# Two projections of a fused RWKV and FP4 kernel taken in high and low parts, with small moves in the order of three engines

## The chip, the cores and the metric

The kernel runs on one core of one Trainium2 chip. Its engines are TensorE (PE; PEld is its weight load), VectorE (DVE), ScalarE (ACT), GpSimd (POOL) and SyncE (SP, which issues most DMAs). The metric is the device time of one execution in microseconds (us).

## What is computed

The input x is 4 x 1024 x 256 (batch, time, channel) in float32. A layer norm is followed by two branches, and their sum is added to x.

```python
xn = layernorm(x)
# attention branch
dxa = shift(xn) - xn
lora_h = tanh((xn + dxa * miu_x) @ A_lora)            # 5 groups of 32
xx[f] = xn + dxa * (lambda_[f] + lora_h[f] @ B_lora[f])   # f = W, K, V, R, G
k, v, r = xx[K] @ Wk.T, xx[V] @ Wv.T, xx[R] @ Wr.T
g = silu(xx[G] @ Wg.T)
w = td_miu + tanh(xx[W] @ td_A) @ td_B
y = wkv6(r, k, v, w, u)          # linear attention with decay exp(-exp(w)), per head of 64
attention = groupnorm(y) * g @ Wo.T
# FFN branch: inputs and weights quantised in blocks of 16 to FP4 values
h = silu(fp4(xn) @ fp4(w_gate).T) * (fp4(xn) @ fp4(w_up).T)
out = x + attention + fp4(h) @ fp4(w_down).T
```

## The kernel before

Time is cut into 8 chunks ("steps") of 128 positions, and a step holds all four batches (512 columns). Every engine runs its own queue in an order written out by hand, with semaphores between them. A step has two parts. `front(step)` transposes and shifts the normalised rows, makes the LoRA input, the five mixes `xx` and the projections K, V, R and G, and between these it finishes the chunk before (output of its attention, its FFN units 4 to 7). `levels(step)` runs the recurrence as seven levels (`level(step, 0)` to `6`), each a set of small matmuls followed by a `rescale` on VectorE, with FFN units 0 to 3 between them. Step 0 has no chunk before it, and quantises the FFN weights instead (`weight_norm`, `weight_abs`, `weight_round`, `scale_weights`).

A mix goes through three engines: TensorE multiplies the LoRA part into PSUM (`mix`), VectorE's `stream` (L1039) forms (lambda + mix) * dx, GpSimd's `add_x` (L1354) adds xn, and TensorE projects it. All projections are float32 matmuls. V (L563) has the 128 x 128 mixes as weights and moves 256 columns, 8 matmuls in a step; K, R and G (`project`, L339) have the projection's weights and move 512 columns, 4 matmuls each. A float32 matmul stands in the trace as two records. The FFN's gate and up products (L348) are done in another way: input and weights are split into a high part, rounded to `float32r`, and a low part that is the rest, and three products (high by high, high by low, low by high) are added in PSUM. Such a term is one record.

What stands around the change in `front`, engine by engine:

- TensorE: mix R, V, the output projection of the chunk before (L447, which waits for `gated` and for `stream` R), mix G, gate and up of unit 7, R (which waits for `add_attention`), G, then the transposes of the quantised input (`head_transposes_q`, L321), then level 0 (L417), the bonus products (L611) and level 1.
- ScalarE: the two exponentials of the decay (`ee`, then `dt`, L844), `affine` (L780), `head_abs` (L760), `silu` of unit 6 (L742), `head_xn`, and the copies of V (L860, L861), `silu` 7, the copy of R (L869).
- VectorE: `head_norm`, `head_stats`, `decay_tree` (seven dependent products, L1089), `gated` (L1165), `add_down`, `ffn_product` 6 (L1054), `stream` R, `head_round` (L956, L958), `add_attention` (L1173), `stream` G, `ffn_product` 7.
- GpSimd: `add_x` V, `head_rstd` (L1328, L1330, which waits for `head_stats`), `add_x` R, `head_scale` (L1335, which waits for `head_round`), `add_x` G.

Of the kernel before, what the change touches and what calls it, by code (L numbers as in the profile page):

```python
# [26 lines left out]
P = 128  # L27
# [87 lines left out]
def build(nc, x, vecs, w_lora, b_lora, td_a, td_b, w_proj, w_gu, w_dn, ident, masks, head_ones, out):  # L115
    with ExitStack() as ctx:
# [7 lines left out]
        vec = sb("vec", [P, VECS])  # L124
        wproj = sb("wproj", [P, 5, HALVES, C])
        walora = sb("walora", [P, HALVES, P + HS])
# [39 lines left out]
        vlow = sb("vlow", [P, HBS, 2, HS])  # L166
        ktok = sb("ktok", [P, HALVES * B, P])
        state = sb("state", [P, HALVES * B, P])
        yy = sb("yy", [P, B, C])
# [37 lines left out]
        s_k6, s_xnt, s_lh, s_xqt, s_tdh, s_dec = sem("s_k6"), sem("s_xnt"), sem("s_lh"), sem("s_xqt"), sem("s_tdh"), sem("s_dec")  # L207
        s_k, s_v, s_r, s_g, s_ktok, s_z0 = sem("s_k"), sem("s_v"), sem("s_r"), sem("s_g"), sem("s_ktok"), sem("s_z0")
        s_sg, s_hxt, s_wev, s_keep = sem("s_sg"), sem("s_hxt"), sem("s_wev"), sem("s_keep")
# [8 lines left out]
        s_pinit, s_dx, s_xx, s_rk, s_vb = sem("s_pinit"), sem("s_dx"), sem("s_xx"), sem("s_rk"), sem("s_vb")  # L218
        s_lnr, s_yn, s_xq, s_hx, s_wsc = sem("s_lnr"), sem("s_yn"), sem("s_xq"), sem("s_hx"), sem("s_wsc")
        dve_own, act_own, pool_own = sem("dve_own"), sem("act_own"), sem("pool_own")  # L220
        dve_did, act_did, pool_did = Count(), Count(), Count()
# [3 lines left out]
        EARLY_LOADS = 4  # L225
        CONST_LOADS = 14
        GU_EARLY = -(-2 * PIECE // C)
# [34 lines left out]
        def _(sp):  # L262
# [22 lines left out]
            for th in range(2):  # L285
                sp.dma_start(wtdb[th * TD_R:(th + 1) * TD_R, :], td_b).then_inc(s_const, 16)
            sp.dma_start(wproj[:].rearrange("p w h c -> p (w h) c"), w_proj.rearrange("(w p) c -> p w c", p=P)).then_inc(s_const, 16)
            sp.dma_start(consts[:, 0:2 * HALVES], head_ones).then_inc(s_raw, 16)
# [12 lines left out]
        def _(pe):  # L301
# [140 lines left out]
            def output_projection(step):  # L442

                pe.wait_ge(s_z, through(step))
                for b in range(B):
                    for k in range(HALVES):
                        mm = pe.matmul(pair[1][:, b * C:(b + 1) * C], zz[:, k, b * L:(b + 1) * L], wproj[:, 4, k, :],  # L447
                                       start=(k == 0), stop=(k == HALVES - 1))
                mm.then_inc(s_omm, 1)
# [22 lines left out]
            def front(step, tail=True):  # L472
# [23 lines left out]
                for k in range(HALVES):  # L496
                    pe.matmul(pair[0][:, 0:N], walora[:, k, 0:P], xmt[:, k, :], start=(k == 0), stop=(k == HALVES - 1))  # L497
                for k in range(HALVES):
# [48 lines left out]
                if tail:  # L547
# [4 lines left out]
                    down(prev, 2)  # L552
                pe.wait_ge(s_dec, through(step))
                mix(R_MIX, pair[1])
# [3 lines left out]
                else:  # L558
                    pe.wait_ge(s_k, through(step))
                pe.wait_ge(s_xx, before(step, 5) + 3)  # L560
                for b in range(B):
                    for k in range(HALVES):
                        mm = pe.matmul(pair[0][:, b * C:(b + 1) * C], xx[:, V_MIX, k, b * L:(b + 1) * L], wproj[:, 1, k, :],  # L563
                                       start=(k == 0), stop=(k == HALVES - 1))
                mm.then_inc(s_vmm, 1)
# [9 lines left out]
                else:  # L575
                    pe.wait_ge(s_mix, before(step, 5) + 4)
                pe.wait_ge(s_xx, before(step, 5) + 4)
                project(pair[1], 2, R_MIX).then_inc(s_rmm, 1)
                pe.wait_ge(s_mix, before(step, 5) + 5)
                pe.wait_ge(s_xx, before(step, 5) + 5)  # L580
                project(pair[0], 3, G_MIX).then_inc(s_gmm, 1)
                head_transposes_q(step)

# [18 lines left out]
            def levels(step, more=True, tail=True):  # L602

                level(step, 0)

                if tail:
                    pe.wait_ge(s_hxt, through(step - 1, 4) - 1)
                for hb in range(HBS):
                    c0 = 2 * (hb // B)
                    for t in (slice(0, HS), slice(HS, L)):  # L610
                        mm = pe.matmul(ft[t, hb * HS:(hb + 1) * HS], rk[:, hb, t], consts[:, c0:c0 + HS], start=True, stop=True)  # L611
                mm.then_inc(s_bonmm, 1)
# [38 lines left out]
        def _(act):  # L651
# [119 lines left out]
            def both(ap):  # L771
                return ap.rearrange("p (h n) -> p h n", h=HALVES)

            def affine(step):

                act.wait_ge(s_tyn, through(step))
                if later(step):
                    act.wait_ge(s_omm, before(step))
                for h in range(HALVES):
                    ins = act.activation(zz[:, h, :], pair[0][:, h * N:(h + 1) * N], ACT.Identity,  # L780
                                         bias=vec[:, BETA + h:BETA + h + 1], scale=vec[:, GAMMA + h:GAMMA + h + 1])
                    if h == 0:
                        ins.then_inc(act_own, act_did.one())
                ins.then_inc(s_z0, 1)

            def front(step, tail=True):
# [18 lines left out]
                if not tail:  # L805
                    weight_abs(1)
                    weight_abs(2)
                act.wait_ge(s_lora, through(step))
# [4 lines left out]
                act.activation(lh[0:HS, 2], pair[0][HS:P, 0:N], ACT.Tanh).then_inc(act_own, act_did.one())  # L813
                act.activation(lh[0:HS, 1, 0:N // 2], pair[0][0:HS, N:N + N // 2], ACT.Tanh).then_inc(act_own, act_did.one())
                act.activation(lh[0:HS, 1, N // 2:N], pair[0][HS:P, N:N + N // 2], ACT.Tanh).then_inc(s_lh, 1)
# [22 lines left out]
                for h in range(HALVES):  # L838
                    act.activation(ee[:, h, :].rearrange("p (t n) -> p t n", t=2), pair[1][:].rearrange("p (t h n) -> p h t n", t=2, h=HALVES)[:, h], ACT.Exp,
                                   bias=vec[:, TD_MIU + h:TD_MIU + h + 1]).then_inc(act_own, act_did.one())  # L840
                if tail:
                    hidden(prev, 2)
                act.wait_ge(act_own, act_did.total())
                act.activation(dt[:, 0:HBS * L], ee[:].rearrange("p h n -> p (h n)"), ACT.Exp, scale=-1.0).then_inc(s_dec, 1)  # L844
                if not tail:
                    weight_copy(2)
                    weight_abs(4)
                    head_abs(step)
                if tail:
                    affine(prev)  # L850
                    head_abs(step)
# [8 lines left out]
                act.copy(vlow[0:HS], pair[0][0:HS].rearrange("p (n q j) -> p n q j", q=2, j=HS)).then_inc(act_own, act_did.one())  # L860
                act.copy(vv[:], pair[0][:].rearrange("p (n q j) -> p n q j", q=2, j=HS)).then_inc(s_v, 1)  # L861
                if not tail:
                    weight_abs(5)
# [76 lines left out]
        def _(v):  # L940
# [80 lines left out]
            def shift_mix(step):  # L1021
                v.wait_ge(s_dx, through(step))
                if later(step):
                    v.wait_ge(s_lora, before(step))
                for h in range(HALVES):
# [149 lines left out]
            def add_state(step):  # L1175
# [9 lines left out]
                ins.then_inc(s_state, 1)  # L1185

            def products(step):
                v.wait_ge(s_r, through(step))
# [5 lines left out]
            def first_front(step):  # L1194
                weight_norm(0)
                weight_norm(1)
                weight_round(0)
                weight_round(1)
                v.wait_ge(s_early, 16 * EARLY_LOADS)
                shift_mix(step)  # L1200
                weight_norm(2)
                weight_norm(3)
# [15 lines left out]
                head_round(step)  # L1218
                weight_norm(5)
                stream(step, G_MIX, 4, pair[0])  # L1220
                decay_tree(step)
# [3 lines left out]
            def front(step):  # L1225
# [23 lines left out]
                stream(step, R_MIX, 3, pair[1])  # L1249
                head_round(step)  # L1250
                add_attention(prev)
                stream(step, G_MIX, 4, pair[0])
# [72 lines left out]
        def _(pool):  # L1325
# [67 lines left out]
            def front(step):  # L1393
# [9 lines left out]
                if step + 1 < CHUNKS:  # L1403
                    head_rstd(step + 1)
                add_x(step, R_MIX, 3)
                head_scale(step)
# [84 lines left out]
```

## Time and profile before

| what | value |
|---|---|
| time, median of 3 runs | 670.21 us (668.93 to 670.26) |
| the profiled execution, its own time | 672.22 us |
| span of the profiled execution | 670.4 us |
| mean granted TensorE clock | 0.985 of full speed |
| instructions | 16571 |

The span runs from the first to the last instruction of the profiled execution, and 1.8 us of its own time lie outside it. Busy time is a share of the span; a busy TensorE need not be at its peak. The granted clock is one of two levels, 1.2 or 2.4 GHz, and a mean between them means that part of the stretch ran at each.

### The profile page before, as it was taken

The page shows a single profiled execution, that of the slowest core. Times are in us where ns is not written, and L with a number is a line of the kernel's source. Part 1 is how long each engine was busy: PE and PEld are TensorE (multiplying, and loading weights), DVE is VectorE, ACT ScalarE, POOL GpSimd, SP SyncE. Part 2 cuts the span into 40 slices and gives each one's busy share as a digit, 9 for nine tenths or more (in the row PEclk, how much of TensorE's full clock was granted, in tenths as well). Part 3 has the DMA queues.
Part 4 walks back from the last instruction along what each step waited for, and adds up shares of the span by engine and source line. Part 5 has one row for each costly group of instructions (what it writes and reads, how often), then busy time and mean ns, then how long its engine had stood idle before and what let it go on. Part 6 is the DMA issues. An engine that isn't in the chain of part 4 may idle for free.

```text
span 670.4 us, 16571 instructions
## 1 busy us (share of the span) xinstructions
PE 620.8 (93%) x7034; PEld 458.9 (68%) x7034; DVE 559.5 (83%) x919; ACT 315.1 (47%) x578; POOL 270.9 (40%) x160
## 2 busy tenths in 40 slices
PE   1576999999999999999999999999999999999987
PEld 0233687668857787668857688667867688677975
DVE  5799688988889778987889779987889788887793
ACT  3233275632737355542827346542737236542621
POOL 3355035641275215741274314750365313840151
PEclk9998899999999999999999999999999999999998
DMA  8100000010000200020000100010000000000000
GB/s 286 65 0 0 3 3 1 0 56 11 3 1 0 57 11 2 1 55 12 2 0 1 57 11 1 1 55 12 3 0 1 25 12 1 1 23 3 11 0 31
DMA packets 13689, 13.75 MB, mean 21 GB/s; under 512 B 1648, under 2 KB 13360, under 8 KB 13616
## 3 DMA queue, kind: packets, MB, share of 16 engines
q1 hardware_dynamic: 12784, 12.42, 5.8%
q8 instruction: 55, 0.90, 0.6%
q10 hardware_dynamic: 832, 0.27, 0.2%
q14 instruction: 18, 0.15, 0.1%
HBM read 8.50 MB, written 4.19 MB: 19 GB/s over the span
## 4 chain that ended last, share of the span: by engine, by line
PE 76%; DVE 9%; POOL 7%; issue 5%; ACT 1%; DMA 1%; POOLq 0%; DVEq 0%; ACTq 0%
PE gu L348 16%; PE pair L339 12%; PE ft L381 9%; PE pair L417 7%; PE pair L447 4%; PE pair L563 4%; PE pair L328 4%; PE ft L374 3%; POOL xx L1354 3%; PE pair L497 3%; PE pair L459 2%; PE pair L468 2%; DVE rk_all L1105 2%; DVE xx L1039 2%; PE pair L308 1%
## 5 line engine op out<-in xcount | busy, mean ns | idle before, releaser
L1360 POOL TENSOR_TENSOR raw<-hv,hsc 128x704 f32<-128x704 f32 x32 | 45.4, 1418 | 145.5 <-DVE hv L958 145.5
L381 PE MATMUL ft<-wdn,raw 128*128 128x256 f32 (+1 forms) x384 | 95.9, 391 | 1.5 <-ACT raw L769 0.9
L339 PE MATMUL pair<-xx,wproj 128*128 128x512 f32 x192 | 90.6, 623 | 7.0 <-POOL xx L1354 7.0
L1354 POOL TENSOR_TENSOR xx<-xx,xnt 128x1024 f32<-128x1024 f32 x32 | 78.1, 2441 | 40.6 <-DVE xx L1039 40.6
L348 PE MATMUL gu<-wgu_hi,xqt_hi 128*128 128x352 f32 x256 | 89.6, 350 | 1.8 <-DVE hv L1054 1.7
L381 PEld LDWEIGHTS ft<-wdn,raw 128*128 128x128 f32 (+1 forms) x384 | 68.5, 189 | 25.1 <-issue 10.6
L348 PE MATMUL gu<-wgu_hi,xqt_lo 128*128 128x352 f32 x256 | 82.6, 323 | 0.0
L348 PE MATMUL gu<-wgu_lo,xqt_hi 128*128 128x352 f32 x256 | 82.5, 322 | 0.0
L1105 DVE TENSOR_TENSOR rk_all<-rk_all,dt 128x1024 f32<-128x1024 f32 x48 | 58.9, 1227 | 26.4 <-PE pair L417 26.1
L339 PEld LDWEIGHTS pair<-xx,wproj 128*128 128x128 f32 x192 | 37.1, 199 | 55.6 <-issue 48.1
L742 ACT ACTIVATE sg<-gu 128x352 f32<-128x352 f32 x64 | 29.7, 465 | 87.0 <-PE gu L348 85.5
L1039 DVE SCALAR_TENSOR_TENSOR xx<-pair,vec,dxt 128x512 f32<-128x512 f32 x80 | 55.3, 741 | 5.0 <-PE pair L328 5.0
L417 PEld LDWEIGHTS pair<-rk_all 64*64 64x64 f32 x3072 | 49.3, 134 | 14.1 <-issue 9.3
L417 PE MATMUL pair<-rk_all 64*64 64x32 f32 x3072 | 54.5, 220 | 3.7 <-DVE rk_all L1105 3.4
L348 PEld LDWEIGHTS gu<-wgu_hi,xqt_hi 128*128 128x128 f32 x256 | 48.0, 188 | 12.3 <-issue 8.6
L1423 POOL TENSOR_TENSOR raw<-vv,bon 128x1024 f32<-128x1024 f32 x8 | 15.2, 1904 | 97.4 <-DVE rk_all L1105 97.4
L1054 DVE TENSOR_TENSOR hv<-gu,sg 128x352 f32<-128x352 f32 x64 | 33.1, 518 | 18.9 <-ACT sg L742 12.6
L348 PEld LDWEIGHTS gu<-wgu_lo,xqt_hi 128*128 128x128 f32 x256 | 48.2, 188 | 0.0
L348 PEld LDWEIGHTS gu<-wgu_hi,xqt_lo 128*128 128x128 f32 x256 | 48.1, 188 | 0.0
L956 DVE SCALAR_TENSOR_TENSOR hv<-hmg,hv 128x704 f32<-128x704 bf16 x32 | 37.1, 1160 | 7.8 <-ACT hmg L750 7.7
L328 PE MATMUL pair<-lh,wblora 32*128 32x512 f32 x160 | 36.8, 657 | 5.4 <-ACT vv L861 2.0
L1370 POOL TENSOR_TENSOR gns<-gns,expo 128x16 f32<-128x16 f32 x8 | 23.3, 2911 | 42.0 <-DVE gns L988 42.0
(152 smaller groups left out, 1261.0 us busy)
## 6 DMA issues: line engine op xcount, KB each, us to landing
xl<-in_x SPq DMA_DIRECT2D x8, 512.0 KB, 4.5
out<-raw SPq DMA_DIRECT2D x8, 384.0 KB, 5.0
wproj<-in_w_proj SPq DMA_DIRECT2D x1, 1280.0 KB, 6.5
out<-raw SPq DMA_DIRECT2D x8, 128.0 KB, 1.7
raw<-in_w_gu SPq DMA_DIRECT2D x1, 768.0 KB, 5.9
raw<-in_w_dn SPq DMA_DIRECT2D x1, 704.0 KB, 6.5
raw<-in_w_gu SPq DMA_DIRECT2D x1, 640.0 KB, 7.6
wblora<-in_b_lora SPq DMA_DIRECT2D x10, 32.0 KB, 5.5
```

What stands on the lines that cost most here:

```text
L328: return pe.matmul(to[:, h * N:(h + 1) * N], wblora[rows, t, h * P:(h + 1) * P], lh[rows, t, :], start=True, stop=True)
L339: mm = pe.matmul(to[:, h * N:(h + 1) * N], wproj[:, w, k, h * P:(h + 1) * P], xx[:, f, k, :], start=(k == 0), stop=(k == HALVES - 1))
L348: mm = pe.matmul(gu[:, part * 512:part * 512 + HI], xs[:, k, b * L:(b + 1) * L], ws[:, k, c0:c0 + HI], start=(n == 0), stop=(n == len(term ...
L381: mm = pe.matmul(dn, hxt[0:w, t, :], wdn[0:w, t, :], start=(t == 0), stop=(t == KT - 1))
L417: mm = pe.matmul(to[half, c0:c0 + HS // 2].rearrange("p (n m) -> p n m", m=m), kk[rows, hb, half], odd, start=True, stop=True)
L742: act.activation(sg[:, u % 2, :], gu[:, 0:HI], ACT.Silu).then_inc(s_sg, 1)
L956: v.scalar_tensor_tensor(blocks, binade, FLAT, blocks, ALU.max, ALU.add).then_inc(dve_own, dve_did.one())
L1039: ins = v.scalar_tensor_tensor(xx[:, f, h, :], src[:, h * N:(h + 1) * N], lam, dxt[:, h, :], ALU.add, ALU.mult)
L1054: v.tensor_tensor(hidden_blocks(u), blocked(gu[:, 512:512 + HI]), blocked(sg[:, u % 2, :]), ALU.mult).then_inc(s_hm, 1)
L1105: v.tensor_tensor(odd_even, odd_even, bcast(over, m), ALU.mult).then_inc(s_up, 1)
L1354: pool.tensor_tensor(x3, x3, xnt0, ALU.add).then_inc(s_xx, 1)
L1360: pool.tensor_tensor(blocked(hx[:, b % 2, :]), row_blocks(b), bcast(hsc[:, b % 2, 0, :], BLOCK), ALU.mult).then_inc(s_hx, 1)
```

## The change

V and R are taken in three terms of high and low parts, as the FFN's products are. Their weights have a high copy `wvr` (ScalarE) and a low rest `wvr_lo` (GpSimd), made once in step 0. In every step ScalarE makes the high part of mix V (`v_high`), GpSimd its low part (`v_low`), ScalarE the high part of mix R (`r_high`) and VectorE its low part (`r_low`); both mixes use the same two buffers `xx_hi` and `xx_lo`. The weights' DMA is cut into three. Besides, `head_transposes_q` goes behind level 0, the bonus products move 16 columns in place of 64, the LoRA product signals after its first half, mix R waits for `ee` alone, and in step 0 `weight_round(1)` goes behind `shift_mix`.

```diff
         # TensorE, front
                 for k in range(HALVES):
-                    pe.matmul(pair[0][:, 0:N], walora[:, k, 0:P], xmt[:, k, :], start=(k == 0), stop=(k == HALVES - 1))
+                    mm = pe.matmul(pair[0][:, 0:N], walora[:, k, 0:P], xmt[:, k, :], start=(k == 0), stop=(k == HALVES - 1))
+                mm.then_inc(s_lora, 1)
...
-                pe.wait_ge(s_dec, through(step))
+                pe.wait_ge(s_ee, through(step, 2))
                 mix(R_MIX, pair[1])
...
-                pe.wait_ge(s_xx, before(step, 5) + 3)
+                if not tail:
+                    pe.wait_ge(s_wvrlo, 1)
+                pe.wait_ge(s_vhi, through(step))
+                pe.wait_ge(s_vlo, through(step))
                 for b in range(B):
-                    for k in range(HALVES):
-                        mm = pe.matmul(pair[0][:, b * C:(b + 1) * C], xx[:, V_MIX, k, b * L:(b + 1) * L], wproj[:, 1, k, :],
-                                       start=(k == 0), stop=(k == HALVES - 1))
+                    at = slice(b * L, (b + 1) * L)
+                    terms = [(k, xs, ws) for k in range(HALVES) for xs, ws in ((xx_hi, wvr[:, 0]), (xx_hi, wvr_lo[:, 0]), (xx_lo, wvr[:, 0]))]
+                    for n, (k, xs, ws) in enumerate(terms):
+                        mm = pe.matmul(pair[0][:, b * C:(b + 1) * C], xs[:, k, at], ws[:, k, :], start=(n == 0), stop=(n == len(terms) - 1))
                 mm.then_inc(s_vmm, 1)
...
-                pe.wait_ge(s_xx, before(step, 5) + 4)
-                project(pair[1], 2, R_MIX).then_inc(s_rmm, 1)
+                pe.wait_ge(s_rhi, through(step))
+                pe.wait_ge(s_rlo, through(step))
+                for h in range(HALVES):
+                    out_c = slice(h * P, (h + 1) * P)
+                    terms = [(k, xs, ws) for k in range(HALVES) for xs, ws in ((xx_hi, wvr[:, 1]), (xx_hi, wvr_lo[:, 1]), (xx_lo, wvr[:, 1]))]
+                    for n, (k, xs, ws) in enumerate(terms):
+                        mm = pe.matmul(pair[1][:, h * N:(h + 1) * N], ws[:, k, out_c], xs[:, k, :], start=(n == 0), stop=(n == len(terms) - 1))
+                mm.then_inc(s_rmm, 1)
...
-                head_transposes_q(step)
         # TensorE, levels
                 level(step, 0)
+                head_transposes_q(step)
...
-                        mm = pe.matmul(ft[t, hb * HS:(hb + 1) * HS], rk[:, hb, t], consts[:, c0:c0 + HS], start=True, stop=True)
+                        mm = pe.matmul(ft[t, hb * HS:hb * HS + BLOCK], rk[:, hb, t], consts[:, c0:c0 + BLOCK], start=True, stop=True)
         # ScalarE
+            def v_high(step):
+                act.wait_ge(s_xx, before(step, 5) + 3)
+                if later(step):
+                    act.wait_ge(s_rmm, before(step))
+                act.copy(xx_hi[:], xx[:, V_MIX]).then_inc(s_vhi, 1)
+            def r_high(step):
+                act.wait_ge(s_xx, before(step, 5) + 4)
+                act.wait_ge(s_vmm, through(step))
+                act.copy(xx_hi[:], xx[:, R_MIX]).then_inc(s_rhi, 1)
...
                 if not tail:
                     weight_abs(1)
+                    act.wait_ge(s_const, 16 * CONST_LOADS)
+                    act.copy(wvr[:], wvr_raw).then_inc(s_wvr, 1)
                     weight_abs(2)
...
                     weight_abs(4)
+                    v_high(step)
                     head_abs(step)
                 if tail:
+                    v_high(step)
                     affine(prev)
                     head_abs(step)
...
                 act.copy(vv[:], pair[0][:].rearrange("p (n q j) -> p n q j", q=2, j=HS)).then_inc(s_v, 1)
+                r_high(step)
         # VectorE
+            def r_low(step):
+                v.wait_ge(s_rhi, through(step))
+                v.wait_ge(s_vmm, through(step))
+                v.tensor_tensor(xx_lo[:], xx[:, R_MIX], xx_hi[:].bitcast(F32), ALU.subtract).then_inc(s_rlo, 1)
...
                 weight_round(0)
-                weight_round(1)
                 v.wait_ge(s_early, 16 * EARLY_LOADS)
                 shift_mix(step)
+                weight_round(1)
...
                 stream(step, R_MIX, 3, pair[1])
                 head_round(step)
+                r_low(step)
                 add_attention(prev)
         # GpSimd
+            def v_low(step):
+                pool.wait_ge(s_vhi, through(step))
+                pool.tensor_tensor(xx_lo[:], xx[:, V_MIX], xx_hi[:].bitcast(F32), ALU.subtract).then_inc(s_vlo, 1)
...
                 scale_weights(1)
+                pool.wait_ge(s_wvr, 1)
+                pool.tensor_tensor(wvr_lo[:], wvr_raw, wvr[:].bitcast(F32), ALU.subtract).then_inc(s_wvrlo, 1)
                 scale_weights(2)
...
                 add_x(step, V_MIX, 2)
                 if step + 1 < CHUNKS:
                     head_rstd(step + 1)
+                v_low(step)
                 add_x(step, R_MIX, 3)
```

## Rows read from the trace of the kernel before

**Rows 1.** The page's first part: busy us, share of the span, instructions.
```profile
PE 620.8 (93%) x7034; PEld 458.9 (68%) x7034; DVE 559.5 (83%) x919; ACT 315.1 (47%) x578; POOL 270.9 (40%) x160
```
**Rows 2.** Chain that ended last, in order of time: start us, us, what.
```profile
285.24 3.65 PE pair L563 x16
...
361.67 3.65 PE pair L563 x16
```
**Rows 3.** Timeline of PE, one step: start, us, line, tiles, count [idle before].
```profile
285.17 3.72 PE L563 MATMUL pair<-wproj,xx 128*128 128x256 f32 x16
288.73 3.62 PE L447 MATMUL pair<-wproj,xmt 128*128 128x256 f32 x16
...
293.60 0.32 PE L348 MATMUL gu<-wgu_lo,xqt_hi 128*128 128x352 f32 x1
...
295.20 0.32 PE L348 MATMUL gu<-wgu_hi,xqt_lo 128*128 128x352 f32 x1
295.36 7.03 PE L339 MATMUL pair<-xx,wproj 128*128 128x512 f32 x16
302.23 1.04 PE L321 MATMUL gu<-consts,xv 128*128 128x128 f32 x8
303.19 1.14 PE L417 MATMUL pair<-rk_all 64*64 64x32 f32 x64
...
305.75 1.13 PE L417 MATMUL pair<-rk_all 64*64 64x32 f32 x64 [0.34 <-DVE rk_all L1105]
```
**Rows 4.** Timeline of POOL, the same step.
```profile
284.13 0.20 POOL L1330 TENSOR_TENSOR lns<-lns 128x4 f32<-128x4 f32 x1
288.15 3.09 POOL L1354 TENSOR_TENSOR xx<-xx,xnt 128x1024 f32<-128x1024 f32 x1 [3.82 <-DVE xx L1039]
292.40 1.94 POOL L1335 TENSOR_TENSOR xv<-xv,xsc 128x1024 f32<-128x1024 f32 x1 [1.16 <-DVE xv L958]
295.00 2.17 POOL L1354 TENSOR_TENSOR xx<-xx,xnt 128x1024 f32<-128x1024 f32 x1 [0.66 <-DVE xx L1039]
```
**Rows 5.** Timeline of DVE, the same step.
```profile
284.77 1.22 DVE L1165 TENSOR_TENSOR xmt<-xmt,gg 128x1024 f32<-128x1024 f32 x1
...
286.24 0.52 DVE L1054 TENSOR_TENSOR hv<-gu,sg 128x352 f32<-128x352 f32 x1
286.68 1.40 DVE L1039 SCALAR_TENSOR_TENSOR xx<-pair,vec,dxt 128x512 f32<-128x512 f32 x2
287.99 1.21 DVE L956 SCALAR_TENSOR_TENSOR xv<-xmg,xv 128x1024 f32<-128x1024 bf16 x1
289.24 3.08 DVE L958 SCALAR_TENSOR_TENSOR xv<-xmg,xv 128x1024 f32<-128x1024 bf16 x1
...
293.52 1.40 DVE L1039 SCALAR_TENSOR_TENSOR xx<-pair,vec,dxt 128x512 f32<-128x512 f32 x2
```
**Rows 6.** Timeline of ACT, the same step.
```profile
281.83 1.44 ACT L780 ACTIVATE xmt<-pair,vec 128x512 f32<-128x512 f32 x2
...
285.53 0.46 ACT L742 ACTIVATE sg<-gu 128x352 f32<-128x352 f32 x1
```
**Rows 7.** Groups by form, SBUF copies of ACT: busy us, mean ns.
```profile
L698 ACT COPY far<-near 64x1024 f32<-64x1024 f32 x8 | 8.3, 1042 | 0.3
```
**Rows 8.** Timeline of DVE, 284.3 to 284.7 us: the tree's last three products.
```profile
284.25 0.60 DVE L1089 TENSOR_TENSOR dt<-dt 128x32 f32<-128x32 f32 x3
```
**Rows 9.** Line L1089, all its products: ns min/median/max.
```profile
L1089 DVE TENSOR_TENSOR dt<-dt x56: 166/224/2276, 63.2 to 589.9; 128x512 f32<-128x512 f32 x8, 128x256 f32<-128x256 f32 x8, 128x128 f32<-128x128 f32 x8, 128x64 f32<-128x64 f32 x8
```
**Rows 10.** Who waited for whom: us in total, times, longest.
```profile
PEld pair L328 <- ACT lh L815: 3.6, 8, 2.0
```
**Rows 11.** Step 0: timelines of DVE and of PE.
```profile
19.97 2.53 DVE L1026 SCALAR_TENSOR_TENSOR xmt<-dxt,vec,xnt 128x512 f32<-128x512 f32 x2
...
66.03 6.68 PE L339 MATMUL pair<-xx,wproj 128*128 128x512 f32 x8 [3.10 <-POOL xx L1354]
```

More of the change, by code:

```diff
@@ L124, in build @@
         vec = sb("vec", [P, VECS])
-        wproj = sb("wproj", [P, 5, HALVES, C])
+        wproj = sb("wproj", [P, 3, HALVES, C])
+        wvr = sb("wvr", [P, 2, HALVES, C], F32R)
+        wvr_lo = sb("wvr_lo", [P, 2, HALVES, C], F32R)
+        xx_hi = sb("xx_hi", [P, HALVES, N], F32R)
+        xx_lo = sb("xx_lo", [P, HALVES, N], F32R)
         walora = sb("walora", [P, HALVES, P + HS])
@@ L167, in build @@
         ktok = sb("ktok", [P, HALVES * B, P])
+        wvr_raw = ktok[:].rearrange("p n i -> p (n i)").rearrange("p (w h c) -> p w h c", w=2, h=HALVES)
         state = sb("state", [P, HALVES * B, P])
@@ L207, in build @@
         s_k6, s_xnt, s_lh, s_xqt, s_tdh, s_dec = sem("s_k6"), sem("s_xnt"), sem("s_lh"), sem("s_xqt"), sem("s_tdh"), sem("s_dec")
-        s_k, s_v, s_r, s_g, s_ktok, s_z0 = sem("s_k"), sem("s_v"), sem("s_r"), sem("s_g"), sem("s_ktok"), sem("s_z0")
+        s_ee, s_k, s_v, s_r, s_g, s_ktok, s_z0 = sem("s_ee"), sem("s_k"), sem("s_v"), sem("s_r"), sem("s_g"), sem("s_ktok"), sem("s_z0")
         s_sg, s_hxt, s_wev, s_keep = sem("s_sg"), sem("s_hxt"), sem("s_wev"), sem("s_keep")
@@ L219, in build @@
         s_lnr, s_yn, s_xq, s_hx, s_wsc = sem("s_lnr"), sem("s_yn"), sem("s_xq"), sem("s_hx"), sem("s_wsc")
+        s_wvr, s_wvrlo, s_vhi, s_vlo, s_rhi, s_rlo = sem("s_wvr"), sem("s_wvrlo"), sem("s_vhi"), sem("s_vlo"), sem("s_rhi"), sem("s_rlo")
         dve_own, act_own, pool_own = sem("dve_own"), sem("act_own"), sem("pool_own")
@@ L225, in build @@
         EARLY_LOADS = 4
-        CONST_LOADS = 14
+        CONST_LOADS = 16
         GU_EARLY = -(-2 * PIECE // C)
@@ L286, in _ @@
                 sp.dma_start(wtdb[th * TD_R:(th + 1) * TD_R, :], td_b).then_inc(s_const, 16)
-            sp.dma_start(wproj[:].rearrange("p w h c -> p (w h) c"), w_proj.rearrange("(w p) c -> p w c", p=P)).then_inc(s_const, 16)
+            proj_rows = w_proj.rearrange("(w p) c -> p w c", p=P)
+            sp.dma_start(wvr_raw.rearrange("p w h c -> p (w h) c"), proj_rows[:, 2:6]).then_inc(s_const, 16)
+            sp.dma_start(wproj[:, 0], proj_rows[:, 0:2]).then_inc(s_const, 16)
+            sp.dma_start(wproj[:, 1:3].rearrange("p w h c -> p (w h) c"), proj_rows[:, 6:10]).then_inc(s_const, 16)
             sp.dma_start(consts[:, 0:2 * HALVES], head_ones).then_inc(s_raw, 16)
@@ L446, in output_projection @@
                     for k in range(HALVES):
-                        mm = pe.matmul(pair[1][:, b * C:(b + 1) * C], zz[:, k, b * L:(b + 1) * L], wproj[:, 4, k, :],
+                        mm = pe.matmul(pair[1][:, b * C:(b + 1) * C], zz[:, k, b * L:(b + 1) * L], wproj[:, 2, k, :],
                                        start=(k == 0), stop=(k == HALVES - 1))
@@ L576, in front @@
                     pe.wait_ge(s_mix, before(step, 5) + 4)
-                pe.wait_ge(s_xx, before(step, 5) + 4)
-                project(pair[1], 2, R_MIX).then_inc(s_rmm, 1)
+                pe.wait_ge(s_rhi, through(step))
[6 more added lines that the diff above has]
+                mm.then_inc(s_rmm, 1)
                 pe.wait_ge(s_mix, before(step, 5) + 5)
                 pe.wait_ge(s_xx, before(step, 5) + 5)
-                project(pair[0], 3, G_MIX).then_inc(s_gmm, 1)
-                head_transposes_q(step)
+                project(pair[0], 1, G_MIX).then_inc(s_gmm, 1)
             def finish(step):
@@ L806, in front @@
                     weight_abs(1)
+                    act.wait_ge(s_const, 16 * CONST_LOADS)
+                    act.copy(wvr[:], wvr_raw).then_inc(s_wvr, 1)
                     weight_abs(2)
-                act.wait_ge(s_lora, through(step))
+                act.wait_ge(s_lora, before(step, 2) + 1)
                 if later(step):
@@ L813, in front @@
                 act.activation(lh[0:HS, 2], pair[0][HS:P, 0:N], ACT.Tanh).then_inc(act_own, act_did.one())
+                act.wait_ge(s_lora, through(step, 2))
                 act.activation(lh[0:HS, 1, 0:N // 2], pair[0][0:HS, N:N + N // 2], ACT.Tanh).then_inc(act_own, act_did.one())
@@ L839, in front @@
                     act.activation(ee[:, h, :].rearrange("p (t n) -> p t n", t=2), pair[1][:].rearrange("p (t h n) -> p h t n", t=2, h=HALVES)[:, h], ACT.Exp,
-                                   bias=vec[:, TD_MIU + h:TD_MIU + h + 1]).then_inc(act_own, act_did.one())
+                                   bias=vec[:, TD_MIU + h:TD_MIU + h + 1]).then_inc(s_ee, 1)
                 if tail:
                     hidden(prev, 2)
-                act.wait_ge(act_own, act_did.total())
+                act.wait_ge(s_ee, through(step, 2))
                 act.activation(dt[:, 0:HBS * L], ee[:].rearrange("p h n -> p (h n)"), ACT.Exp, scale=-1.0).then_inc(s_dec, 1)
@@ L1023, in shift_mix @@
                 if later(step):
-                    v.wait_ge(s_lora, before(step))
+                    v.wait_ge(s_lora, before(step, 2))
                 for h in range(HALVES):
@@ L1250, in front @@
                 head_round(step)
+                r_low(step)
                 add_attention(prev)
@@ L1404, in front @@
                     head_rstd(step + 1)
+                v_low(step)
                 add_x(step, R_MIX, 3)
```

## The prediction

> **What bounds the kernel now.** I read the page's first part, then the chain of waits, then the timelines of the four engines for one step. TensorE is busy for 93% of the span and VectorE for 83% [rows 1], so TensorE looks like the only bound. The chain shows that V of one step and V of the next lie 76.43 us apart [rows 2]; seven such steps (1 to 7), and step 0 with its weights, make the span. Inside a step TensorE runs from V to level 0 without a gap [rows 3]: V takes 285.17 to 288.73, 3.56 us; R and G together 295.36 to 302.23, so 3.43 each, and G starts at 298.79. The reader should see, next, how near VectorE and GpSimd are behind it. G needs the mix G that GpSimd finishes at 295.00 + 2.17 = 297.17 [rows 4], only 1.6 us before G starts. That mix hangs on `stream` G (293.52), which stands at the end of a VectorE queue without gaps worth naming from `gated` (284.77) on [rows 5]. So TensorE leads a second chain by 1.6 us per step. All times below are on the clock of this step before the change.
>
> **The terms on TensorE.** A one-pass term of 352 columns starts 0.16 us after the one before it (293.60 to 295.20, ten of them) [rows 3]. V gets 24 terms of 256 columns in place of 8 float32 products. Each lies between the 128-column transposes (302.23 to 303.19, eight, 0.12 us each) and that 0.16, so V costs 2.9 to 3.8 us; I take 2.9, as columns by clock would put 256 near the low end. R gets 12 terms of 512 columns, between half of a float32 record (0.21) and 0.16 x 512/352 = 0.23: 2.6 to 2.8, I take 2.7. The saving is 0.7 each if nothing else ends last, and V's could be -0.3.
>
> **What V now waits for.** `v_high` is a ScalarE copy of 1024 columns out of SBUF; the nearest is the 1.04 us copy [rows 7]. It goes ahead of `affine` (281.83) [rows 6], so it ends near 282.9. `v_low` comes behind `head_rstd`, whose last product ends at 284.33, and is a GpSimd pass of two 1024-column inputs, 1.94 us when undisturbed [rows 4]. V can start at about 286.4, 1.2 us later than now. The float32 V needed none of this.
>
> **Who pays for `v_low`.** In the rows, GpSimd and VectorE passes with two SBUF inputs don't run together. `head_round`'s two passes have the same operands, and take 1.21 and 3.08 us [rows 5]: GpSimd's `add_x` R, asked for at 288.15, lasts 3.09 because it begins only when the first pass is over (289.2 + 1.9 = 291.1), and the second pass finishes 1.1 us behind that [rows 4, 5]. The decay tree shows it too: its products take 0.22 us in the median and 2.28 at most [rows 9]. `v_low` becomes ready at 284.33, while the last three products of the tree run, each waiting for the one before (284.25, 0.2 us each) [rows 8]. It slips into the gap behind the first and holds the other two, and `gated` behind them, from 284.45 to 286.35: 1.9 us on VectorE's queue. Behind `gated` stand `ffn_product` 6, `stream` R, `head_round`, `add_attention` and `stream` G, and for these wait the output projection, R and G. If they ran side by side, this would cost nothing here; what is left is then `silu` 6, pushed from 285.53 to 286.57 [rows 6], so `ffn_product` 6 at 287.0 in place of 286.24 [rows 5]: 0.8. I take 1.9.
>
> The Trainium skill's page "SBUF — State Buffer", section "Who interferes with whom", says that a VectorE instruction with two SBUF inputs contends with a GpSimd instruction that reads SBUF, and that whichever issues first has the shared pair for its whole length. It speaks against this change, which adds two such instructions to a step; by it this place costs 1.9 us, without it 0.8. The trace agrees, with the 3.08 us above.
>
> **`r_low` on VectorE.** It stands between `head_round` and `add_attention`, has the form of `gated` (two SBUF inputs, 1024 columns, 1.22 us) [rows 5], and lies on the second chain: 1.2 us if it starts at once. It needs `r_high`, which waits for `add_x` R. That one ends at 291.24, `head_round` at 292.32 [rows 4, 5], and both move together: 1.08 us, against 1.04 for the copy and two hand-overs between engines of some 0.05 to 0.08 (`head_round`'s end to `head_scale`'s start at 292.40 is 0.08). So `r_low` and GpSimd's `head_scale` ask for the same port within about 0.02 us. If VectorE is first, `head_scale` loses time that it has; if GpSimd is first, `r_low` stands for its 1.94 us. So 1.2 or 3.1, with no row that decides; I take 1.2, the undisturbed length, and keep 3.1 for the range.
>
> **The sum on a step with a chunk before it.** The second chain gets 1.9 + 1.2 = 3.1 later and had 1.6 to spare: G starts 1.5 later. TensorE itself is no longer the bound there: V ends at 286.4 + 2.9 = 289.3, and the output projection then waits for `stream` R (288.08 + 1.9 = 290.0); mix G, unit 7 and R follow, and R ends 0.7 us before mix G is there. So the price of V's and R's terms drops out of the sum.
>
> The small moves give something back. The LoRA signal frees mix W and K of a wait of 3.6 us in total, 2.0 of it once in step 0, so 0.2 in each other step [rows 10]. Behind level 0 the transposes fill the 0.34 that TensorE idles before level 1 [rows 3]; the gain is 0 to 0.3, and more only from the shorter bonus products, which level 1's `rescale` bounds. I take 0.3. Waiting for `ee` alone gives nothing here, as mix R runs just ahead of V (285.17), long past the exponentials [rows 3, 6]. Net: 1.5 - 0.2 - 0.3 = 1.0 us per step, 7.0 over seven.
>
> **Step 0.** VectorE reaches `shift_mix` (19.97) earlier, as `weight_round(1)` goes behind it, by up to 2.5 us, the length of that pass [rows 11]. Against it stand `wvr_lo` and `v_low` on GpSimd (1.9 each, partly hidden) and `r_low` (1.2) ahead of the mix G for which G already waits 3.1 us there; G then takes 6.68, which is near twice 3.43, the lower clock level [rows 11, 3]. The two extra DMA issues land before anything reads them. I put it at 0, from -2.5 to +3.
>
> **The total.** The profiled execution has 672.2 us (1.8 outside its span); with 7.0 more it is 679.2. It stands 2.0 above the median of the runs shown, 670.2, so on their scale the forecast is 677 us.
>
> **The rivals.**
>
> - *GpSimd wins the port at `r_low` too.* Then `add_attention` and with it R and mix G come another 1.9 us later: 2.9 per step, 20.3 in all, 690 us. For it: the tie above. Against it: nothing but the 0.02 us. It decides when `r_high` takes over some 1.05 us.
> - *The port does not hold VectorE at `v_low`.* The chain gets 0.8 + 1.2 later, G 0.4 later, less 0.5: -0.1 per step, 669.5 us, no change that can be told. Against it: the 3.08 us pass [rows 5].
> - *Faster: the second chain hides its additions.* This is the other side, and it hangs on one thing: that the additions to the chain up to mix G stay below its slack of 1.6 us, so that TensorE remains the bound. Then V starts 1.2 late, V saves 0.7, R 0.7, the moves 0.5: 0.7 per step, 665 us; if V did not wait either, 1.9 per step, 657 us. For it: TensorE's 93% against VectorE's 83% [rows 1]. Against it: `r_low` alone takes 1.2 of the 1.6, and `silu` 6 is 0.8 late.
> - *The terms are no shorter.* At 0.16 us each V would take 3.8 us; by the sum above that is hidden until 290.0, so the time stays 677.
>
> **How the numbers follow.** The forecast (677 us) gets 0.42, the lost port 0.23, no hold at `v_low` 0.15, the faster case 0.20. The forecast's own range, with step 0's -2.5 to +3 and 0.3 either way per step, is 673 to 682. For 8 in 10 it has to reach up to the second case and down to the faster one: 665 to 691. A change of under 0.2% (1.3 us) can't be told from none. Slower: 0.42 + 0.23 and a little of the third, 0.67. Within 0.2%: 0.11, most of the third. Faster: 0.22, the last and the third's remainder.
>
> **What would show it.** TensorE idle ahead of V, waiting for GpSimd's `xx_lo`, by about 1.2 us a step; V's terms 0.12 us apart, R's 0.22. The last products of the decay tree, or `gated`, drawn out by about 1.9 us. `r_low` at 1.2 us (forecast) or near 3.1 (the first rival), and G waiting for `add_x` G by some 0.9. The step 77.4 us long, not 76.43. The prediction is wrong if `v_low` and the tree run side by side, if TensorE shows no gap ahead of G, or if step 0 moves by more than 3 us.

## The result, and the profile after

The changed kernel takes 682.34 us (median of 4 runs, 682.16 to 682.79), the kernel before, timed beside it, 669.57 (4 runs, 665.96 to 670.26). The ratio, estimated from all these runs, is 1.021, with an interval of 1.0179 to 1.0241: slower, by 12.8 us between the medians. The forecast of 677 us had the right sign and the right mechanism, and was 5 us short. The profiled execution after has 682.49 us, with a span of 680.6 at a mean granted clock of 0.969 of full speed. Before, it had a span of 670.4 at 0.985.

The first part of the page after, then the line of the page's fourth part that shares the chain that ended last among the engines, first before, then after:

```profile
PE 617.8 (91%) x7130; PEld 468.4 (69%) x7130; DVE 588.4 (86%) x927; ACT 333.4 (49%) x595; POOL 298.1 (44%) x169
...
PE 76%; DVE 9%; POOL 7%; issue 5%; ACT 1%; DMA 1%; POOLq 0%; DVEq 0%; ACTq 0%
...
PE 57%; DVE 26%; POOL 8%; issue 6%; ACT 2%; DMA 1%; POOLq 0%; DVEq 0%; ACTq 0%
```

TensorE has 3.0 us less work than in [rows 1] in a span 10.2 us longer, and VectorE has 28.9 us more. A good quarter of the chain now runs on VectorE, against 9% before. The price was therefore paid in waits of TensorE, and the length of a step shows where. These are the LoRA products (start us, us) at the head of steps 4 and 5 in the chain of the kernel after:

```profile
341.50 1.91 PE pair L506 x4
...
419.51 1.91 PE pair L506 x4
```

A step takes 78.01 us, against the 76.43 of [rows 2]: 1.58 more, where the forecast had 1.0. From the LoRA product of step 1 to that of step 7 the six periods give 9.7 us. Step 0 is 0.55 shorter, and the last step with the finish is 1.1 longer. That makes 10.2, the difference of the two spans.

The chain of the same step of the kernel after, from the decay tree to G, says what sets this length (start us, us, what):

```profile
365.08 0.20 DVE dt L1126
...
365.31 2.22 DVE dt L1126
...
367.55 0.07 DVE dt L1126
...
367.63 1.22 DVE xmt L1202
...
378.96 2.20 POOL xx L1398
381.16 0.14 issue
381.29 1.10 PE pair L348 x2
```

Two of the tree's last three products, each 0.2 us and less in [rows 8], are as they were; the middle one stands for 2.22 us. The timeline of GpSimd in that step shows what ran meanwhile:

```profile
364.95 0.20 POOL L1374 TENSOR_TENSOR lns<-lns 128x4 f32<-128x4 f32 x1
365.10 2.38 POOL L1402 TENSOR_TENSOR xx_lo<-xx,xx_hi 128x1024 fp32r<-128x1024 f32 x1
...
375.26 2.98 POOL L1379 TENSOR_TENSOR xv<-xv,xsc 128x1024 f32<-128x1024 f32 x1 [1.17 <-DVE xv L995]
378.96 2.19 POOL L1398 TENSOR_TENSOR xx<-xx,xnt 128x1024 f32<-128x1024 f32 x1 [0.72 <-DVE xx L1076]
```

`v_low` (L1402) begins at 365.10, as one small product of the tree runs, and ends at 367.48. The next product ends 0.04 later. VectorE's timeline shows the rest of the queue, with ScalarE's line of `r_high` behind it:

```profile
363.31 4.40 DVE L1126 TENSOR_TENSOR dt<-dt 128x512 f32<-128x512 f32 x7
367.63 1.22 DVE L1202 TENSOR_TENSOR xmt<-xmt,gg 128x1024 f32<-128x1024 f32 x1
...
375.20 1.23 DVE L1227 TENSOR_TENSOR xx_lo<-xx,xx_hi 128x1024 fp32r<-128x1024 f32 x1
...
377.48 1.40 DVE L1076 SCALAR_TENSOR_TENSOR xx<-pair,vec,dxt 128x512 f32<-128x512 f32 x2
```

```profile
374.12 1.05 ACT L803 CAST xx_hi<-xx 128x1024 fp32r<-128x1024 f32 x1 [1.43 <-POOL xx L1398]
```

And TensorE's (in brackets: idle before, and what ended it):

```profile
367.63 0.35 PE L578 MATMUL pair<-wvr,xx_hi 128*128 128x256 f32 x1 [1.57 <-POOL xx_lo L1402]
...
370.46 0.28 PE L578 MATMUL pair<-wvr,xx_lo 128*128 128x256 f32 x1
370.99 0.48 PE L456 MATMUL pair<-wproj,xmt 128*128 128x256 f32 x1 [0.25 <-DVE xx L1076]
...
377.72 0.40 PE L597 MATMUL pair<-xx_hi,wvr 128*128 128x512 f32 x1
...
380.27 0.39 PE L597 MATMUL pair<-xx_lo,wvr 128*128 128x512 f32 x1
381.29 3.67 PE L348 MATMUL pair<-xx,wproj 128*128 128x512 f32 x8 [0.64 <-POOL xx L1398]
```

To compare with before, take `head_rstd`'s last product as zero (284.13 in [rows 4], 364.95 after); it starts 23.47 us behind the step's LoRA product before and 23.45 after, so nothing has shifted up to there. Then `gated` starts 2.04 later than in [rows 5], and `stream` G 3.14 later. Mix G is ready 3.16 later. R starts 1.54 later than the 295.36 of [rows 3], and G 1.68 later than 298.79. In this step TensorE idles in front of V, the output projection and G, where it had no gap.

That is so in steps 4 to 7. In steps 1 to 3 the chain takes another way, here in step 3:

```profile
287.09 2.34 POOL xx_lo L1402
...
289.56 4.60 PE pair L578 x24
...
303.53 3.43 PE pair L348 x8
```

V waits for `v_low` there too, but then most of its terms run at the lower clock level (see the last section). From V's start to level 0 TensorE has no gap, and it ends last, though by little: these steps take 78.05 to 78.10 us. The queue of VectorE is as late as in step 4 (`stream` G starts 9.86 us behind V's first term in step 3 and 9.85 in step 4), so at the upper level it would set the length here as well.

### The profile page after: what moved, and what is told of

It reads as the page before. It is cut to its first block, busy times and chain, and to the rows that moved or that the text cites. A ratio compares the mean times of both kernels' runs of the same rounds, so it can differ in the third digit from the quotient of the medians.

```text
span 680.6 us, 16823 instructions
## 1 busy us (share of the span) xinstructions
PE 617.8 (91%) x7130; PEld 468.4 (69%) x7130; DVE 588.4 (86%) x927; ACT 333.4 (49%) x595; POOL 298.1 (44%) x169
## 4 chain that ended last, share of the span: by engine, by line
PE 57%; DVE 26%; POOL 8%; issue 6%; ACT 2%; DMA 1%; POOLq 0%; DVEq 0%; ACTq 0%
PE gu L357 13%; PE ft L390 9%; PE pair L426 7%; PE pair L348 5%; DVE xx L1076 3%; PE ft L383 3%; DVE xv L989 2%; DVE dt L1126 2%; DVE xv L995 2%; PE pair L456 2%; PE pair L578 2%; PE pair L597 2%; PE pair L506 2%; PE pair L468 2%; PE pair L477 2%
## 5 line engine op out<-in xcount | busy, mean ns | idle before, releaser
L1142 DVE TENSOR_TENSOR rk_all<-rk_all,dt 128x1024 f32<-128x1024 f32 x48 | 60.9, 1269 | 20.5 <-PE pair L426 20.5
L348 PE MATMUL pair<-xx,wproj 128*128 128x512 f32 x128 | 60.2, 614 | 5.6 <-POOL xx L1398 5.6
L348 PEld LDWEIGHTS pair<-xx,wproj 128*128 128x128 f32 x128 | 24.0, 196 | 38.8 <-issue 38.3
```

The lines of the kernel that those rows point to most:

```text
L348: mm = pe.matmul(to[:, h * N:(h + 1) * N], wproj[:, w, k, h * P:(h + 1) * P], xx[:, f, k, :], start=(k == 0), stop=(k == HALVES - 1))
L1142: v.tensor_tensor(odd_even, odd_even, bcast(over, m), ALU.mult).then_inc(s_up, 1)
```

## The experiments

My theory: the loss is VectorE's queue, made longer by 2.0 us where `v_low` on GpSimd holds the tree, and by 1.2 where `r_low` runs, less the 1.6 that G had to spare. The rivals: TensorE's own waits for the new mixes set the length, or the moves that came with the change cost something. "Before" was timed beside every kernel, with medians of 668.87 for e1, e4, e5 and e6, of 668.77 for e2, e3 and e7, and of 671.25 for e8.

**e1: the moves alone**, with V and R in float32. Edit to the kernel before:

```diff
-                pe.wait_ge(s_dec, through(step))
+                pe.wait_ge(s_ee, through(step, 2))
                 mix(R_MIX, pair[1])
...
-                head_transposes_q(step)
...
                 level(step, 0)
+                head_transposes_q(step)
...
-                weight_round(1)
                 shift_mix(step)
+                weight_round(1)
```

with the early LoRA signal and the 16-column bonus products as in the change.

> All the small moves, and V and R in float32 as before. If the second chain (VectorE and GpSimd up to mix G) carries the loss, the moves alone give back what level 0 shows, 0.25 us a step over eight steps, and some 1 to 2 us in step 0: 666 us, 0.994 of before. If the moves are part of the loss, by the transposes behind level 0 or by the LoRA signal, the time is 670 us or more.

Measured 665.72 us (664.35 to 666.27), ratio 0.995 [0.9926, 0.9974]. The moves gain: little, but clear of 1. A step is 76.25 us (below, LoRA products of two steps in e1's chain), so they give 0.18 a step. Of the 3.2 us between the medians the later steps make some 1.2, so most of the gain is in step 0. In the profiled executions the LoRA product of step 1 starts at 102.52, against 107.83 before. Of these 5.3 us, 2.7 come from the earlier first LoRA product (19.81 in e1, 22.56 before); a part of the rest goes with the clock level in step 0, where V took 5.41 us before and 3.72 in e1. Executions of one kernel differ in their clock: those of before have means of 0.984 to 0.995.

```profile
331.28 1.91 PE pair L497 x4
...
407.55 1.91 PE pair L497 x4
```

**e2: V in float32**, R in three terms, with the moves. Edit to the changed kernel:

```diff
-                pe.wait_ge(s_vhi, through(step))
-                pe.wait_ge(s_vlo, through(step))
+                pe.wait_ge(s_xx, before(step, 5) + 3)
...
-                        mm = pe.matmul(pair[0][:, b * C:(b + 1) * C], xs[:, k, at], ws[:, k, :], start=(n == 0), stop=(n == len(terms) - 1))
+                        mm = pe.matmul(pair[0][:, b * C:(b + 1) * C], xx[:, V_MIX, k, b * L:(b + 1) * L], wv32[:, k, :],
+                                       start=(k == 0), stop=(k == HALVES - 1))
...
-                v_low(step)
```

Besides, V's float32 weights come by a DMA of their own, `v_high` goes, and `r_high` and `r_low` no longer wait for V.

> The change, with V in float32 as before (no high and low part of mix V) and R in three terms. Port theory: the low part of R adds 1.1 us to the second chain, which fits into its slack of 1.6, and R's terms give TensorE 0.7 less what G then waits for its mix, so 0.2 to 0.3 a step beside the 0.2 of the moves: steps of 76.0 us, 664 to 666 us in all. If VectorE's extra pass counts in full whatever the slack, the steps are 77.4 us and the time 674 us. If TensorE alone counted, all of R's 0.7 came back: steps of 75.5 us, 661 us.

Measured 664.01 us (663.05 to 665.92), ratio 0.9931 [0.9909, 0.9953]: the fastest version, though its interval overlaps that of e1. A step is 75.98 us. `r_low` alone fits into the 1.6 us that G had to spare. As R is 0.7 us shorter, G waits, but only 0.20 us (TensorE's timeline):

```profile
369.56 3.67 PE L350 MATMUL pair<-xx,wproj 128*128 128x512 f32 x8 [0.20 <-POOL xx L1396]
```

**e3: R in float32**, V in three terms, with the moves (R's weights by a DMA of their own):

```diff
-                pe.wait_ge(s_rhi, through(step))
-                pe.wait_ge(s_rlo, through(step))
+                pe.wait_ge(s_xx, before(step, 5) + 4)
...
-                        mm = pe.matmul(pair[1][:, h * N:(h + 1) * N], ws[:, k, out_c], xs[:, k, :], start=(n == 0), stop=(n == len(terms) - 1))
+                        mm = pe.matmul(pair[1][:, h * N:(h + 1) * N], wr32[:, k, h * P:(h + 1) * P], xx[:, R_MIX, k, :],
+                                       start=(k == 0), stop=(k == HALVES - 1))
...
-                r_high(step)
...
-                r_low(step)
```

> The change, with R in float32 as before (no high and low part of mix R) and V in three terms. Port theory: the 2.0 us hold stays, the output projection still waits for mix R, and the longer R of 3.4 us then ends last ahead of G: steps of 77.7 us, 678 us, hardly less than with both projections in terms. If the low part of R costs its 1.1 us beside the hold, its removal shows: steps of 77.0 us, 673 us.

Measured 681.54 us (680.83 to 682.37), ratio 1.0187 [1.0163, 1.0211]: 3.5 us above what I expected. e3's chain and its windows (of V's terms in steps 4 and 6: start:end, us, busy times, granted clock, DMA share, GB/s) show why:

```profile
418.51 1.91 PE pair L508 x4
...
497.05 1.91 PE pair L508 x4
574.84 1.91 PE pair L508 x4
```

```profile
366.00:370.40 4.40, 4.30 (x24) 4.20 (x24) 0.66 0.01 4
522.50:527.00 4.50, 3.11 (x24) 2.93 (x24) 1.00 0.02 4
```

Step 6 (from 497.05) is 77.79 us, near the expected 77.7, and V ran there at the upper level of the clock. In steps 1 to 5 the lower level held for V's first half and more, V took some 1.2 us longer, and they last 78.5 to 78.7. So V's three terms, without R's, lose nearly as much as the whole change does (1.0187 against 1.021), part of it by the clock.

**e4: `v_low` on VectorE**, between the tree and `gated`:

```diff
+            def v_low(step):
+                v.wait_ge(s_vhi, through(step))
+                v.tensor_tensor(xx_lo[:], xx[:, V_MIX], xx_hi[:].bitcast(F32), ALU.subtract).then_inc(s_vlo, 1)
...
                 decay_tree(step)
+                v_low(step)
                 gated(prev)
```

> The change, with the low part of mix V made on VectorE between the decay tree and the gate, not on GpSimd. Port theory: the tree is no longer held for 2.0 us, VectorE pays 1.1 for the subtraction in its place, so a step becomes 0.9 shorter, 6 to 7 us in all: 675 to 676 us, and the tree takes 2.4 us again, not 4.4. Rival, that TensorE's wait ahead of V is the loss: V starts only about 0.4 us earlier, so 3 us in all, 679 us. Rival, that VectorE's load counts and not the port: VectorE gets 1.1 us more work in each step, so 682 us or more.

Measured 677.85 us (675.38 to 680.74), ratio 1.0135 [1.0091, 1.0179]. In e4 VectorE's timeline has the tree at its old length, with the pass of 1.22 us behind it; TensorE's has G, which still waits for mix G:

```profile
361.76 2.37 DVE L1126 TENSOR_TENSOR dt<-dt 128x512 f32<-128x512 f32 x7
364.05 1.22 DVE L1226 TENSOR_TENSOR xx_lo<-xx,xx_hi 128x1024 fp32r<-128x1024 f32 x1
```

```profile
378.84 3.67 PE L348 MATMUL pair<-xx,wproj 128*128 128x512 f32 x8 [0.67 <-POOL xx L1404]
```

Five of its six steps from LoRA product to LoRA product take 77.09 us, 0.92 less than after: the hold of 2.04 has become a pass that delays `gated` by 1.13 (364.05 to 365.18). (Step 3, with 78.97, has V at the lower clock level.) The same pass costs less on the busier engine. The profiled execution, 675.66 us, is what the theory gave. Three of the six runs stood at 680.0 to 680.7, with a mean granted clock of 0.970 to 0.975 against 0.977 in the others. One step at the lower level costs 1.9 us here, but no trace shows how many such steps those runs had.

**e5: no low part of mix V** (`v_low` and the term that uses it are left out, so V lacks that part), and **e6: no low part of mix R** (likewise):

```diff
-                    terms = [(k, xs, ws) for k in range(HALVES) for xs, ws in ((xx_hi, wvr[:, 0]), (xx_hi, wvr_lo[:, 0]), (xx_lo, wvr[:, 0]))]
+                    terms = [(k, xs, ws) for k in range(HALVES) for xs, ws in ((xx_hi, wvr[:, 0]), (xx_hi, wvr_lo[:, 0]))]
...
-                v_low(step)
```

> The change, with the low part of mix V left out: V in two terms, no GpSimd pass for it. Port theory: the 2.0 us hold goes; what is left on the chain is the later silu 6 (0.8) and the low part of R (1.1) against a slack of 1.6, so a step is 0.2 to 0.3 longer than before: 670 to 672 us. If the low part of R is the larger share, 677 us or more.

> The change, with the low part of mix R left out: R in two terms, no VectorE pass for it. Port theory: the 2.0 us hold stays, 0.5 of it beyond the slack, with 0.16 for TensorE's gap ahead of G and 0.25 back from level 0: 0.4 a step, 672 us. Rival, that TensorE is the bound through its own waits: it gets back the four terms of 0.23 us, 0.9 a step, 676 us.

e5: 670.97 us (669.61 to 672.22), ratio 1.0027 [1.0005, 1.0049], steps of 76.68. e6: 674.03 us (673.07 to 676.11), ratio 1.0076 [1.0046, 1.0106], steps of 76.75 where V ran at the upper clock level and of 77.37 elsewhere. Each of the two passes, left out, gives back some 1.3 us a step. e5 is as expected. e6 stands between the 672 us of the theory and the 676 of its rival; where V ran at the upper level its step is 0.32 us above before, near the 0.4 expected, and G waits for mix G even then, so TensorE's own terms are not what ends last there:

```profile
299.44 3.67 PE L348 MATMUL pair<-xx,wproj 128*128 128x512 f32 x8 [0.33 <-POOL xx L1395]
```

In e5 VectorE's timeline has the tree at 2.36 us again, and the smaller item of the prediction comes to light: `ffn_product` 6 waits for a late `silu`.

```profile
357.83 2.36 DVE L1125 TENSOR_TENSOR dt<-dt 128x512 f32<-128x512 f32 x7
...
362.30 0.53 DVE L1090 TENSOR_TENSOR hv<-gu,sg 128x352 f32<-128x352 f32 x1 [0.64 <-ACT sg L761]
```

**e7: the same `v_low` on GpSimd, begun later**, once `gated` is over:

```diff
                 pool.wait_ge(s_vhi, through(step))
+                if tail:
+                    pool.wait_ge(s_z, through(step - 1))
                 pool.tensor_tensor(xx_lo[:], xx[:, V_MIX], xx_hi[:].bitcast(F32), ALU.subtract).then_inc(s_vlo, 1)
```

> The change, with the same GpSimd pass for the low part of mix V, but begun only when VectorE is through the decay tree and the gate. The work is the same, only its place in time differs. Port theory: the tree takes 2.4 us again, as nothing asks for the port beside it, and the 2.0 us move to TensorE: V waits about 3 us and R and G follow, so the time stays at 680 to 683 us. If the hold of the tree were the whole loss, the time would fall to that without the pass, 671 us; if the tree is slow for another reason, it stays at 4.4 us.

Measured 698.15 us (697.55 to 699.26), ratio 1.0439 [1.0417, 1.0461]: the hold of the tree goes as expected, the size was missed by 15 us. e7's timelines of VectorE and GpSimd, then of TensorE:

```profile
369.25 2.37 DVE L1126 TENSOR_TENSOR dt<-dt 128x512 f32<-128x512 f32 x7
...
372.90 2.35 POOL L1404 TENSOR_TENSOR xx_lo<-xx,xx_hi 128x1024 fp32r<-128x1024 f32 x1 [1.80 <-DVE xmt L1202]
```

```profile
375.40 0.55 PE L578 MATMUL pair<-wvr,xx_hi 128*128 128x256 f32 x1 [3.40 <-POOL xx_lo L1404]
...
380.64 0.60 PE L456 MATMUL pair<-wproj,xmt 128*128 128x256 f32 x2
```

With the same instruction on the same engine, the tree is 4.40 us long when `v_low` starts inside it and 2.37 when it starts behind it. But V now waits 3.40 us, and then, in this step, all its 24 terms run at the lower clock level, 0.21 apart: 5.2 us to the output projection in place of 3.4. `r_high` waits for V, as both mixes share `xx_hi`, and VectorE idles 3.90 us ahead of `r_low`. Steps take 80.7 to 80.8 us where all of V is at the lower level, and 79.8 to 79.9 where a part of it is. So e7 settles what makes the tree long, and its total says only that a later V costs more than the hold.

**e8: `r_low` behind `add_attention`:**

```diff
                 head_round(step)
-                r_low(step)
                 add_attention(prev)
+                r_low(step)
                 stream(step, G_MIX, 4, pair[0])
```

> The change, with the low part of mix R behind the attention's addition on VectorE, not ahead of it, so that GpSimd's scaling of the quantised input asks for the port first. Port theory: the scaling takes 1.9 us again, not 3.0, and the low part of R waits for it and is drawn out from 1.2 to about 2.1 us; stream G and with it G come 0.8 to 0.9 later in each of seven steps: steps of 78.9 us, 688 us. If the two don't exclude one another, VectorE's queue is as long as before and the time stays at 682 us.

Measured 686.14 us (685.87 to 687.14), ratio 1.0242 [1.0207, 1.0277], steps of 78.72. Timelines of GpSimd and VectorE in e8, first in step 4, then in step 7:

```profile
377.68 1.93 POOL L1379 TENSOR_TENSOR xv<-xv,xsc 128x1024 f32<-128x1024 f32 x1 [1.16 <-DVE xv L995]
...
378.11 1.22 DVE L1210 TENSOR_TENSOR raw<-pair,xl 128x1024 f32<-128x1024 f32 x1 [0.50 <-PE pair L456]
379.25 1.45 DVE L1227 TENSOR_TENSOR xx_lo<-xx,xx_hi 128x1024 fp32r<-128x1024 f32 x1
```

```profile
613.34 1.94 POOL L1379 TENSOR_TENSOR xv<-xv,xsc 128x1024 f32<-128x1024 f32 x1 [1.16 <-DVE xv L995]
...
613.18 1.21 DVE L1210 TENSOR_TENSOR raw<-pair,xl 128x1024 f32<-128x1024 f32 x1
614.32 2.04 DVE L1227 TENSOR_TENSOR xx_lo<-xx,xx_hi 128x1024 fp32r<-128x1024 f32 x1
```

`head_scale` is undisturbed now and the time is longer all the same, so its delay is no part of the loss. In step 7 `r_low` is drawn out to 2.04 us, as expected. In steps 1 to 6 `add_attention` first waits 0.32 to 0.55 us for the output projection, which V's lower clock level makes late, and `r_low` then lasts only 1.40 to 1.64. Wait and length make 1.95 or 1.96 in each of these steps, and in all seven `r_low` ends 1.07 to 1.09 us behind `head_scale`. So that wait costs nothing of its own: what makes a step 0.7 longer than after is that `head_scale` has the port first (expected: 0.8 to 0.9).

## Why the prediction was right, and what it mis-sized

**The hold of the tree by `v_low`: right.** Forecast 1.9 us, measured 2.04. e4, e5 and e7 show that it is the meeting of `v_low` and the tree that costs it. The Trainium skill's "SBUF — State Buffer", section "Who interferes with whom", says that a VectorE instruction with two SBUF inputs contends with a GpSimd instruction that reads SBUF, that the pair of ports which they share is an exclusive lock, and that issue order decides who blocks; these runs agree, with 4.40 us for the tree where they meet and 2.37 where they don't. The rival without a hold is out.

**`r_low`: right, by luck.** Forecast 1.2, measured 1.23, and `stream` G is later by 1.10 more than `gated`. The prediction had a tie there, and no row that decided it. In steps 1 to 7 VectorE was first, by 0.06 us: `r_high` (374.12, 1.05 long) was over when `head_round` ended, `r_low` followed that end on its own engine by 0.02, and `head_scale` started 0.08 behind it. The hand-over from `add_x` R to `r_high` took 0.03, where the forecast had 0.05 to 0.08. `r_low` takes 1.22 to 1.23 us, and `head_scale` is drawn from 1.94 to 2.98 and still has 0.7 to spare. (In step 0 the two do not meet; that is the 1930 below.) The rows of these two passes after (ns: lowest, median, highest):

```profile
L1227 DVE TENSOR_TENSOR xx_lo<-xx,xx_hi x8: 1219/1226/1226, 62.2 to 608.7; 128x1024 fp32r<-128x1024 f32 x8
```

```profile
L1379 POOL TENSOR_TENSOR xv<-xv,xsc x8: 1930/2974/2981, 58.9 to 608.7; 128x1024 f32<-128x1024 f32 x8
```

So the first rival, at 690 us, did not occur.

**The slack: right.** Mix G comes 3.16 us later, forecast 3.1, and eats the 1.6 of slack. The faster rival needed additions below 1.6. Together they are twice that; e2 shows that it holds for R alone.

**TensorE's terms: right, and without worth here.** At the upper clock level V's stand 0.12 us apart and R's 0.23, as taken. In steps 1 to 3 most of V's are 0.21 apart, at the lower level; the forecast had no such loss. It uses up the gaps of TensorE there, so that these three steps have none ahead of G, which the prediction had named as a sign of being wrong; in steps 4 to 7, where V keeps the upper level, the gap is there. V waits 1.57 us, not 1.2, since `v_low` takes 2.38 us and not 1.94. The prediction had R end 0.7 us before mix G in one place and G wait 0.9 in another (its own times give 0.9); G waits 0.64.

**The step's net, 1.58 against 1.0: the sum that failed.** In the steps with V at the upper level G starts 1.68 later, not 1.5: TensorE restarts 0.14 after mix G is there, a hand-over that did not exist while it never waited. From G to level 0 it takes 3.60 us after (381.29 to 384.89) and 3.44 before, 0.16 more, which the forecast did not have. K, which waits for its mix before the change too, takes 3.60 us there as well (272.95 to 276.55), so the price of a projection that starts behind a wait stood in the trace. The moves behind level 0 give 0.26 (worked out: 1.68 + 0.16 - 1.58), close to the 0.3. The LoRA signal's 0.2 is not there; e1's steps gain 0.18 from all moves together. The forecast took a wait of mix W that went away for a gain, without asking what ends last behind it. That is mix K from GpSimd: K waits 0.27 us for it before and 0.42 after. The lines of TensorE, before and after:

```profile
272.95 3.67 PE L339 MATMUL pair<-xx,wproj 128*128 128x512 f32 x8 [0.27 <-POOL xx L1354]
```

```profile
353.76 3.67 PE L348 MATMUL pair<-xx,wproj 128*128 128x512 f32 x8 [0.42 <-POOL xx L1398]
```

**The total.** The six periods, the last step and the finish are 10.8 us longer together, where the forecast had 7.0; step 0 is 0.55 shorter (forecast 0). So the 679.2 us on the scale of the profiled executions became 682.5. That step 0 came out so near to 0 is partly luck. In e1 it is 5.3 us shorter than before; the change keeps 0.55 of that, so its new passes take some 4.8 there, and a part of both figures is the clock level of single executions. The medians differ by 12.8, the spans by 10.2: the profiled execution before stands 2.7 above the median of its runs, and the one after 0.15. So the 682.3 us lies at the very end of the forecast's own range, 673 to 682, and well inside the 665 to 691 that the rivals had widened it to. What makes runs of the kernel before scatter between 666 and 672 us stays open.

## What to carry to other kernels

Fewer cycles on the busiest engine were worth nothing here, as what prepares them was put on a second chain that was only 1.6 us behind. Measure that slack first, and add up every pass that the change puts on that chain. A GpSimd pass of two SBUF inputs that became ready inside a run of short dependent VectorE instructions cost VectorE 2.04 of its 2.38 us; place such a pass by what VectorE does at that moment, or put it on VectorE. When a change is a bundle, time its parts: here the moves and R gain 0.7% together, and V's three terms lose more than that.

## What the runs showed of the hardware

The granted clock fell ahead of V or in the middle of it, after waits of 1.6 us in some steps and not in others, in e4 in one step after a wait of 0.91, and in e7, after 3.4, in steps 1 to 6 alike. The windows of V's terms after, in steps 3 and 4, columns as above:

```profile
287.50:294.00 6.50, 4.44 (x24) 4.38 (x24) 0.74 0.01 3
365.60:371.00 5.40, 3.11 (x24) 2.94 (x24) 1.00 0.01 3
```

In step 3 TensorE had idled 1.55 us ahead of V, in step 4 1.57; in the first the terms go from 0.12 to 0.21 us apart behind the ninth, in the second they never do. In steps 1 to 3 this makes V 1.4 to 1.5 us longer from first to last term. Nearly all of it is hidden (periods of 78.05 to 78.10 against 78.01): it fills the 0.25 us that TensorE idles ahead of the output projection in step 4 and the 0.64 ahead of G, and the restarts behind these gaps go. In e3, e6, e7 and one step of e4 the lower level lies on the path: 0.6 us a step in e6, 0.7 to 0.9 in e3, 1.9 in e4; in e7 no step is free of it. In e8 it makes no step longer, as shown there. What makes one step lose the clock and its neighbour keep it, no row here tells.
